# Two elementwise products of a linear-attention core: split between VectorE and GpSimd, or wholly on VectorE

### Which function is being tuned?

```python
k = jnp.repeat(k, rep, axis=1)
v = jnp.repeat(v, rep, axis=1)
qp = _softmax_kernel(q, rand_matrix)      # sin and cos features
kp = _softmax_kernel(k, rand_matrix)
kv = jnp.einsum('bhsf,bhsd->bsfd', kp, v)
out = jnp.einsum('bhsf,bsfd->bhsd', qp, kv)
out = out.reshape(b, s, HID)
return out @ Wo.T + bo
```

```python
for e in range(N_EXPERTS):
    h = jax.nn.silu(flat @ Wu[e]) * (flat @ Wg[e])
    out = out + combine[:, e:e + 1] * (h @ Wd[e])
```

### What does the change do?

Both products of the core are now done by VectorE alone, each in one instruction over all 4 heads of a step. GpSimd's part of them is left out, with the semaphores on which it counted and VectorE's waits for them; GpSimd goes from the scatter of layer 2 to the wait ahead of the gathers.

```diff
-POOL_K, POOL_V = 3, 2
@@ GpSimd
-            def products(j, r, turn):
-
-                if later(j, 2):
-
-                    pool.wait_ge(dots_done, j - 1)
-                pool.wait_ge(feat_ready, 2)
-                q, k, _ = core_parts(turn, r)
-                nc.gpsimd.tensor_tensor(prod_k[r % 2][:, 0:POOL_K], q[:, 0:POOL_K], k[:, 0:POOL_K], ALU.mult).then_inc(prod_k_ready, 1)
-                if later(j, 2):
-                    products_v(*core_before(j, r, turn))
-
-            def products_v(_, r, turn):
-
-
-                pool.wait_ge(qkv_ready[1], NT)
-                d, v = dots_and_values(turn, r)
-                nc.gpsimd.tensor_tensor(prod_v[r % 2][:, 0:POOL_V], d[:, 0:POOL_V], v[:, 0:POOL_V], ALU.mult).then_inc(prod_v_ready, 1)
-
+            pool.wait_ge(own_v, NBLK)
             ring = RING[1]
-            for j in range(ring + 1):
-                products(j, j % ring, j // ring)
-            steps(pool, products, ring + 1, NBLK)
-            for j in range(NBLK - 2, NBLK):
-                pool.wait_ge(dots_done, j + 1)
-                products_v(j, j % ring, j // ring)
-
-            pool.wait_ge(prod_v_ready, NBLK)
-            pool.wait_ge(own_v, NBLK)
@@ VectorE
-                V.tensor_tensor(prod_k[r % 2][:, POOL_K:], q[:, POOL_K:], k[:, POOL_K:], ALU.mult).then_inc(own_k, 1)
+                V.tensor_tensor(prod_k[r % 2], q, k, ALU.mult).then_inc(own_k, 1)
@@
-                V.tensor_tensor(prod_v[r % 2][:, POOL_V:], d[:, POOL_V:], v[:, POOL_V:], ALU.mult).then_inc(own_v, 1)
+                V.tensor_tensor(prod_v[r % 2], d, v, ALU.mult).then_inc(own_v, 1)
@@
                 dve.wait_ge(own_k, j + 1)
-                dve.wait_ge(prod_k_ready, j + 1)
@@
                 dve.wait_ge(own_v, j + 1)
-                dve.wait_ge(prod_v_ready, j + 1)
```

More of the change, by code:

```diff
@@ L359, in build @@
             sem(n) for n in ("main_done", "exp_done", "vcur_ready", "pv_done", "oT_ready", "oTT_done", "o_den", "o_ready"))
-        rot_ready, rotT_done, rotT_ready, angle_done, angle_ready, args_ready, feat_ready, core_done, sq_ready, sine_ready, own_k, own_v, prod_k_ready, prod_v_ready, dots_done = (
+        rot_ready, rotT_done, rotT_ready, angle_done, angle_ready, args_ready, feat_ready, core_done, sq_ready, sine_ready, own_k, own_v, dots_done = (
             sem(n) for n in ("rot_ready", "rotT_done", "rotT_ready", "angle_done", "angle_ready", "args_ready", "feat_ready", "core_done",
                                 "sq_ready", "sine_ready", "own_k", "own_v",
-                                "prod_k_ready", "prod_v_ready", "dots_done"))
+                                "dots_done"))
         attn_stored, attn_in = sem("attn_stored"), sems("attn_in", B)
```

### What did one profiled run look like?

How to read it: one execution, slowest core, us unless ns; L and a number is a source line. 1 busy time by engine, 2 the same in 40 slices (tenths; PEclk the granted TensorE clock), 3 DMA queues, 4 the chain that set the end, 5 groups by cost and what they waited for, 6 DMA issues and landing times.

```text
span 530.6 us, 8176 instructions
## 1 busy us (share of the span) xinstructions
PE 412.6 (78%) x2664; PEld 268.2 (51%) x2664; DVE 332.9 (63%) x747; ACT 186.0 (35%) x441; POOL 193.9 (37%) x241
## 2 busy tenths in 40 slices
PE   3886889599999999689988978865481866666794
PEld 2643348356666765456656554433230544444562
DVE  4658739543336634558877344276446899999935
ACT  2242420033333235345545555321123444444310
POOL 2227200100000004465534544000730777787574
PEclk9997889799999997889989977995675899999998
DMA  8973767215522217647200500000220233434274
GB/s 297 433 319 128 150 160 152 81 60 170 142 91 89 80 59 145 131 116 286 74 21 11 182 22 2 0 2 0 99 99 10 72 100 107 109 101 110 62 186 140
DMA packets 53697, 61.02 MB, mean 115 GB/s; under 512 B 21504, under 2 KB 49409, under 8 KB 52897
## 3 DMA queue, kind: packets, MB, share of 16 engines
q1 hardware_dynamic: 49577, 51.26, 32.8%
q0 software_dynamic: 3072, 8.39, 4.9%
q10 hardware_dynamic: 1008, 0.85, 0.5%
HBM read 39.45 MB, written 20.84 MB: 114 GB/s over the span
## 4 chain that ended last, share of the span: by engine, by line
PE 44%; DVE 27%; issue 8%; DMA 6%; ACT 5%; SPq 4%; POOL 3%; ACTq 1%; POOLq 0%; DVEq 0%
PE ps L1464 8%; PE ps L1563 5%; PE ps L1390 5%; DVE xnb L1331 4%; PE ps L1546 4%; DVE dots L1325 3%; DMA keys<-k_parts 3%; DVE big L1319 3%; POOL stack L583 3%; PE ps L1513 2%; PE ps L1471 2%; PE ps L1413 2%; PE ps L1515 2%; PE ps L1426 2%; SPq L432 2%
## 5 line engine op out<-in xcount | busy, mean ns | idle before, releaser
L1464 PE MATMUL ps<-wreg,xgT 128*128 x256 | 80.1, 437 | 14.9 <-ACT xgT L789 14.9
L602 POOL TENSOR_SCALAR_AFFINE_SELECT big<-big 128x512 f32<-128x512 f32 x32 | 20.3, 635 | 120.3 <-ACT big L772 114.3
L1464 PEld LDWEIGHTS ps<-wreg,xgT 128*128 128x128 f32 x256 | 45.0, 196 | 24.6 <-issue 16.0
L644 POOL TENSOR_TENSOR big<-stack 128x384 f32<-128x384 f32 x32 | 41.0, 1283 | 40.2 <-DVE dots L1325 20.6
L1479 PE MATMUL ps<-wreg,hT 88*128 (+1 forms) x192 | 53.2, 386 | 1.6 <-DVE hT L1058 0.6
L576 POOL DMA_INDIRECT xg_scratch<-xnb,slot x32 | 33.0, 1032 | 44.2 <-DVE slot L1006 35.0
L1471 PE MATMUL ps<-const,hh 128*88 128x128 f32 (+1 forms) x96 | 23.8, 302 | 30.6 <-DVE hh L1054 28.1
L1413 PE MATMUL ps<-xnb,front 128*128 128x512 f32 (+1 forms) x80 | 40.2, 656 | 0.7 <-DVE stack L1177 0.7
L1109 DVE TENSOR_REDUCE nm<-ps 128x4 f32<-128x1024 f32 x32 | 39.2, 1224 | 2.2 <-PE ps L1520 2.2
L1471 PEld LDWEIGHTS ps<-const,hh 128*88 128x88 f32 (+1 forms) x96 | 10.1, 128 | 53.5 <-DVE hh L1054 40.9
L1050 DVE SCALAR_TENSOR_TENSOR sil<-sil,ps 128x176 f32<-128x176 f32 x32 | 10.8, 337 | 37.4 <-ACT sil L704 37.4
(11 more groups left out here) (199 smaller groups left out, 879.1 us busy)
## 6 DMA issues: line engine op xcount, KB each, us to landing
xg<-xg_scratch SPq DMA_DIRECT2D x64, 128.0 KB, 2.2
yg_scratch<-yb SPq DMA_DIRECT2D x64, 128.0 KB, 1.7
wreg<-in_w_in SPq DMA_DIRECT2D x1, 5632.0 KB
xg_scratch<-yb SPq DMA_DIRECT2D x1, 4096.0 KB, 18.3
wreg<-in_w_in SPq DMA_DIRECT2D x1, 4096.0 KB, 17.1
wreg<-in_w_out SPq DMA_DIRECT2D x1, 2816.0 KB
wreg<-q_parts SPq DMA_DIRECT2D x6, 384.0 KB
wreg<-in_w_out SPq DMA_DIRECT2D x1, 2048.0 KB, 9.4
```

The lines of the kernel that those rows point to most:

```text
L602: nc.gpsimd.affine_select(out=w, in_=w, pattern=[[0, R0], [1, P]], compare_op=ALU.is_ge, fill=0.0, base=0, channel_multiplier=-1).then_inc ...
L644: nc.gpsimd.tensor_tensor(prod_k[r % 2][:, 0:POOL_K], q[:, 0:POOL_K], k[:, 0:POOL_K], ALU.mult).then_inc(prod_k_ready, 1)
L1464: last = mm(bank(1, 2 * width), xgT[:, c, :], w_in[l][:, bass.ds(e, 1), c, :].rearrange("p e n -> p (e n)"), start=c == 0, stop=c == DC - 1)
```

### What were the times without the change?

| | |
|---|---|
| median of 3 runs | 531.54 us (531.22 to 541.31) |
| profiled execution: time, span | 532.35 us, 530.6 us |
| mean granted TensorE clock | 0.906 |
| busy share of the span: TensorE, VectorE, ScalarE, GpSimd | 78%, 63%, 35%, 37% |
| busy us in the stretch 420 to 460 us: TensorE, VectorE, ScalarE, GpSimd | 26.67, 40.00, 17.70, 30.94 |
| the same in the stretch 460 to 500 us | 26.53, 40.00, 17.38, 29.48 |
| granted TensorE clock in both stretches | 1.00 |
| GpSimd's first product, line 644, 128 x 384, x32 | 41.0 us, mean 1283 ns |
| GpSimd's second product, line 653, 128 x 256, x32 | 29.0 us, mean 906 ns |
| VectorE's second sum, line 1331, 128 x 512, x30 in 405 to 500 us | 20.2 us, mean 673 ns |
| VectorE's gating, line 1054, 128 x 128, x32 | 8.8 us, mean 276 ns |

### What did the forecast say?

VectorE was taken to bound layer 2's 32 expert steps: second product +0.41, first -0.29, less overlaps, made 2.90 us a step against 2.83, or 2 to 3.5 us over 29 steps. Forecast 533.5 us, range 527 to 537.

### What happened to the run time?

Change in run time: +2.0%.

The changed kernel took 541.66 us (median of 20 runs, 533.02 to 553.40) against 533.51 us (median of 20, 523.25 to 545.41). The ratio is 1.0197, interval 1.0105 to 1.0288: slower, clear of noise; whether by more than 2% is not decided. Ratios in this document are of the runs within 1.5% of the fastest of their kernel, medians of all runs.

A forecast was written before the change was run, and what follows sets the result against it.

The forecast's parts named there:

- a slightly longer VectorE step: Layer 2's expert loop: VectorE's step goes from 2.83 to 2.90 us, adding 2 to 3.5 us over 29 steps.
- the gathers behind the loop wait for the last store as before: Behind layer 2's expert loop: the gathers still wait for the last store; no extra cost was given.
- the strongest way to slower: Layer 2's loop: strided product 1.3 us, step 3.2, time about 542 us; slower by over 2% had chance 0.05.
- GpSimd's help made VectorE wait: First product in layer 2's loop: 128 elements take 0.28 us alone, mean 0.96 beside GpSimd's product.
- The first product: VectorE in layer 2's loop: 128 to 512 elements, 0.67 us with GpSimd silent, a gain of 0.29 a step.
- The second: Second product, layer 2's loop: 256 to 512 elements, strided excess growing with elements, 1.01 us, 0.41 above its mean of 0.60.

### Why was the prediction wrong?

The prediction said 533.5 us, no change within 2%: a slightly longer VectorE step, 2.90 us for 2.83, and nothing else. The kernel became slower by 8 us in the median of 20 runs (541.66 against 533.51), ratio 1.0197, and by 14 us in a second set (547.08 against 532.95).

**The main cause: a wait of TensorE behind the loop of the 32 expert steps, behind which its clock falls in many executions.** With both products on VectorE alone, the two second products (sums times values) that are left behind the loop take 1.01 to 1.11 us each and not 0.58, so the last rows of the attention are stored about a microsecond later (VectorE's last sum ends 4.9 us behind the last gating, its product in the last expert step; before 3.9). Their trip through memory to TensorE then lasts 5.8 to 6.0 us and not 4.7; why is not shown, but GpSimd's gathers now begin within about 0.3 us of that store and not 1.4 us behind it. TensorE, which went straight from the shared expert's product to the attention's transposes, now idles about 2 us for these rows. In some executions its granted clock then falls from full to half (1.2 of 2.4 GHz), within about a microsecond behind the wait, and the attention projection runs at half: 44.0 us from the last gating to the end where it fell, 31.2 where it did not. Of 27 executions of the changed kernel 14 had a mean clock below 0.89, of 47 of the kernel before 9; one of the 14 was traced.

Two runs show it from both sides. With TensorE's gap filled by six idle matmuls, and the loop as slow as in the changed kernel, the time was 535.38 us against 534.27 before, and one of six executions had a clock below 0.89. With the gap opened in the kernel before, by two needless VectorE products behind its untouched loop, the time was 546.94 us against 534.27, and four of six executions were below 0.89 against one of eleven. The Trainium skill describes the pattern on its page "TensorE: Matmul & The Clock Gate", section "HAM oscillation — how this bites in real kernels": matmuls that wait 3 to 5 us for a DMA between bursts begin the next burst at the lower clock. The traces agree on the pattern, with shorter waits: idle for 2.10 and 2.77 us, and soon behind that a granted clock of 0.50 to the end.

The fall is not the whole of the difference. In the first 20 runs the twelve executions at a clock of 0.89 or more had a median of 538.41 us, still 4.9 us over the 533.51 of the kernel before. The loop is 2.6 us of that; for the rest no run shows a cause.

**The step that failed** is what it says of the part behind the loop, that "the gathers behind the loop wait for the last store as before". The gathers did begin no later (4.8 us behind the last gating, 5.3 before), but this takes them for the only path to the end. The chain that ended last did run through them before; in the changed kernel it runs through the reader of VectorE's last sum: TensorE, whose transposes wait for the attention rows to go out to memory and back. In the kernel before these rows came back just in time (transposes at 508.00 us, the shared product running until then), so there was no slack for the later sum. The prediction had VectorE's two last products dearer by 0.4 us each and did not follow where that went. The 542 us that it named as the strongest way to slower is near the measured 541.66 by luck: it came from a strided product of 1.3 us and a step of 3.2, and these were 1.06 and 2.92.

**The loop was forecast rightly.** Forecast 2.90 us a step, measured 2.92 against 2.83; 29 steps cost 2.6 us, inside the forecast 2 to 3.5 us.

- GpSimd's help made VectorE wait: with GpSimd silent and VectorE's shares as they were, the 128-element product took 0.29 us and not 0.96, the step 2.09 us and the kernel 513.33 us against 532.95. The Trainium skill, page "SBUF — State Buffer", section "Who interferes with whom", has a VectorE instruction with two SBUF inputs contend with a GpSimd instruction that reads SBUF, over ports that are an exclusive lock. The traces agree: 1.08 us for a product that took 0.28 alone; and with only the second product moved it was GpSimd that was held up, 1.86 us for 0.98.
- The first product (query times key features) at 512 elements was forecast at 0.67 us and took 0.72 in the mean.
- The second was forecast at 1.01 us, as a strided read whose cost grows with the elements, and took 1.06 in the mean. With the same number of values read in their order it took 0.70, and the kernel 525.48 us against 532.95. The Trainium skill, page "SBUF — State Buffer", section "Door 1: The DMA port swizzle (why `[64,N]` ≈ `[32,N]`)", has lines of 16 bytes, and a penalty for each access that goes to another line. The trace agrees for VectorE's stride of 64 bytes: 1.03 us against 0.70 for 512 elements.

**Two rivals fell.** That the loop loses TensorE's clock through its slower step: an execution of the changed kernel of low clock, 546.3 us long, had the full clock from 420 to 500 us, and with the step made longer still by one more product, 3.13 us, the kernel took 542.02 us against 535.90, with nine of ten runs at a clock of 0.898 or more. That the loss lies ahead of the loop: in that execution of low clock the loop began at 412.33 us, as before (412.11).

What stays open: the wait makes the fall of the clock frequent, but does not alone decide it. It fell behind a wait of 2.10 us and not behind one of 1.86. With one more matmul in each step the wait stayed (2.06 us), but only two of twelve executions had a low clock, and in the traced one the clock came back after 3.4 us. With the step at 3.13 us the clock of the traced execution was at half as the shared expert's product began, and there was no wait behind it. The kernel before has executions of low clock as well (9 of 47 in three jobs below 0.89); no trace of one was kept, so whether they lose it in the same place is not known.

### What carries over to other kernels?

When an engine's work behind a loop grows, list every reader of its last result, not only the one at the end of the chain, and ask of each whether it had been served just in time. Here a wait of 2 us on TensorE cost 13 us where its clock fell behind it and a long run of matmuls followed; six matmuls of constants in an unused bank carried the engine over. And a single kept profile may have missed the loss by luck: compare the granted clocks of all executions before the difference of two profiles is explained.

### What did the runs show of the hardware?

- The clock was full through a wait of 2.10 us and fell behind it. Once fallen, it stayed at half to the end, although TensorE was busy for 22.35 of the last 27.30 us.
- A VectorE product of 512 elements with one input at a stride of 16 floats took 1.03 us, and 0.70 with the values in the order in which they lie.
- With GpSimd's 70 us of products left out, VectorE's step with its own 128 and 256 elements took 2.09 us and not 2.83; on this kernel the split of two-input products over both engines bought 0.09 us a step.
